# A graph network on one Trainium2 core: the message loops' local part with a table of three bf16 pieces, one-hots before the total, and edge weights from another pass

## The chip, the core and the metric

The kernel runs on one core of one Trainium2 chip, as one launch. The metric is the time of that launch on the device in microseconds. The kernel before took 5302.28 us, the median of three runs (5294.98 to 5319.15).

The core has five engines that run their own instruction streams and meet at semaphores: TensorE (PE, with its weight loads shown as PEld), VectorE (DVE), ScalarE (ACT), GpSimd (POOL) and SyncE (SP). PE writes only to PSUM, which has eight banks. POOL issues the indirect DMAs (gathers), SP the plain ones.

## The reference

There are 3125 nodes of 128 features and 50,000 edges (`src`, `dst`, a type in 0 to 5, and 64 edge features). Four graph layers follow each other, each added to its input and normalised:

```python
# layer 0, twice: mean over incoming edges of x[src], two products
agg = segment_sum(x[src], dst) / max(deg, 1);  out = agg @ Wl.T + b + x @ Wr.T
# layer 1, two rounds of messages in both directions
h_src, h_dst = node_emb[src], node_emb[dst]
m_fwd = mlp(concat([h_src, edge_emb, h_dst]))     # added at dst
m_bwd = mlp(concat([h_dst, edge_emb, h_src]))     # added at src
# layer 2: mean per (node, edge type), a product per type
mean = segment_sum(x[src], dst * 6 + type) / max(cnt, 1)
# layer 3: sum over incoming edges, one product
h = x + segment_sum(x[src], dst)
```

The weight of an edge in layer 2 is one over the count of edges with its type into its target node. The kernel calls it `cw`.

## The kernel before

The edges are first sorted by target block of 128 nodes (25 blocks, `NB`) and source block, into 432 chunks of 128 edges (`NCH`), with padding. Then six loops run over the chunks. Each has 27 bodies of 16 chunks, worked in 8 pairs of chunks (`PAIRS`).

**Linear passes** (`Linear`: a, b, c, d; about 794 to 1335, 1457 to 2002, 4050 to 4655 and 4720 to 5264 us). POOL gathers 128 source rows per chunk (L667), two gathers a pair, into a ring of 8 pairs. DVE makes a one-hot matrix of the targets of each chunk (L1170). PE multiplies it with the gathered rows (L1667), and DVE adds the result to the block's sums (L1158). Pass a also counts types per node; their reciprocals are in `icnt`. Pass c weights each edge with `cw`.

**Message loops** (`Message`, one per layer; about 2060 to 2822 and 3045 to 3806 us). Before each one PE makes the table of both projections of all nodes, 256 fp32 columns per node, in 13 groups (L1758); ACT copies it to `lt` (L870), and SP stores it for the gathers. In the loop the work of a pair n is:

- DVE: `hot(n+2)` makes the one-hots (L1221), `half_total(n)` adds gathered rows and edge part (L1232), `total(n)` adds the local part from PSUM (L1245), `add(n)` adds the sums to the block (L1158).
- PE: `turned(n)` transposes the one-hots (L1677), `local_part(n)` multiplies the turned one-hots with the target block's rows of `lt` (L1684), `sums(n)` multiplies the one-hots with the hidden rows (L1701). An fp32 matmul appears as two records.
- ACT: `turned_out(n)` copies the turned one-hots from PSUM (L876), `relu(n)` makes the hidden rows (L884).
- POOL gathers the table rows for a pair of the next body once `total` of that pair is done. It also needs the index list of that half body, which DVE copies (L1153) after the adds of the fourth pair and at the end of the body.
- SP loads the edge parts (L544) and stores the backward messages (L550), half a body at a time.

The order on each engine is written out by hand. PE goes through `turned(n+1)`, `local_part(n)`, `sums(n-1)`; DVE through `total(n)`, `hot(n+2)`, `half_total(n+1)`, `add(n-1)`; ACT through `turned_out(n+1)`, `relu(n-1)`. At the top of a body PE and DVE load the 16 block numbers of its chunks into registers. PE and DVE need them for the table's and the sums' addresses.

In the first layer only, PE also multiplies the turned one-hots with `icnt` (L1697, 6 columns a chunk), and DVE multiplies with the one-hot of the type (L1254) and sums to `cw` (L1261). After each loop a backward pass gathers the stored messages (L716).

Most tensors lie in one array, `arena`, cut by hand; tiles of different stages share room.

## Time and profile before

| | |
|---|---|
| median of 3 runs | 5302.28 us (5294.98 to 5319.15) |
| the profiled execution, time | 5336.5 us |
| its span | 5334.7 us |
| PE busy | 3540.4 us, 66% |
| POOL busy | 3141.2 us, 59% |
| DVE busy | 2637.6 us, 49% |
| ACT busy | 996.4 us, 19% |
| PE weight loads | 2750.0 us, 52% |
| mean granted PE clock | 0.70 of full speed |

### The profile page before, as it was taken

Reading aid. Unit: us, or ns where it says so; the run is one execution under the profiler, and the core shown is the slowest. Engines: PE = TensorE matmul, PEld = TensorE weight load, DVE = VectorE, ACT = ScalarE, POOL = GpSimd, SP = SyncE. Lnnn points to the kernel's source line nnn. Section 1 sums busy time; section 2 is a strip of 40 time slices with the busy share of each in tenths; the row PEclk is TensorE's granted clock in tenths of the full one; section 3 lists DMA queues with packets and bytes.
Section 4 is the critical chain, followed back from the end, with each engine's and each line's share of the span. In section 5 each row is a group of like instructions: output and inputs, shape, how many; then the busy total and the mean of one; then the engine's idle time right before and its main releaser. Section 6 shows DMA issues by size and latency. Waiting matters only on the chain.

```text
span 5334.7 us, 79634 instructions
## 1 busy us (share of the span) xinstructions
PE 3540.4 (66%) x16960; PEld 2750.0 (52%) x16961; DVE 2637.6 (49%) x8890; ACT 996.4 (19%) x2388; POOL 3141.2 (59%) x3298
## 2 busy tenths in 40 slices
PE   6876648888844447778877777777689444334444
PEld 4665537777633335666656544444566333323333
DVE  6333346665243435777764366666442444454433
ACT  2321210000100003222226522222463000000001
POOL 1077777777177763555556455555551777657772
PEclk9998975555555558888888988888896555555555
DMA  4043432223211144666576566666762222411123
GB/s 112 5 128 132 133 109 52 53 53 50 27 52 52 52 47 110 155 154 155 152 139 174 138 157 155 155 153 155 140 161 87 53 52 53 43 49 52 52 53 31
DMA packets 471920, 511.49 MB, mean 96 GB/s; under 512 B 117733, under 2 KB 383134, under 8 KB 471727
## 3 DMA queue, kind: packets, MB, share of 16 engines
q0 software_dynamic: 138144, 348.28, 27.2%
q1 hardware_dynamic: 333712, 162.40, 12.6%
q8 instruction: 35, 0.57, 0.0%
q14 instruction: 29, 0.24, 0.0%
HBM read 368.30 MB, written 142.14 MB: 96 GB/s over the span
## 4 chain that ended last, share of the span: by engine, by line
PE 37%; issue 18%; POOL 17%; DMA 13%; DVE 8%; DVEq 3%; ACT 2%; POOLq 1%; SPq 0%; ACTq 0%
POOL arena L667 9%; PE psum L1684 8%; PE psum L1667 8%; POOL records L661 7%; PE psum L1677 3%; DMA arena<-table_x,gather_index_ring 3%; PE psum L1664 3%; DMA arena<-table_h,gather_index_ring 3%; PE psum L1701 3%; DMA arena<-table_y,gather_index_ring 3%; DMA arena<-backward_messages,run_of_lane 2%; DVE arena L1221 2%; PE psum L1642 2%; DVE arena L1158 2%; PE psum L1640 2%
## 5 line engine op out<-in xcount | busy, mean ns | idle before, releaser
L1667 PE MATMUL psum<-arena 128*128 128x128 f32 x3456 | 1107.6, 463 | 923.1 <-DMA arena<-table_x,gather_index_ring 340.6
L1158 DVE TENSOR_TENSOR arena<-arena,psum 128x128 f32 (+1 forms) x2844 | 818.2, 288 | 1253.3 <-PE psum L1667 982.7
L1667 PEld LDWEIGHTS psum<-arena 128*128 128x128 f32 x3456 | 835.8, 324 | 1096.5 <-DVE arena L1158 798.5
L667 POOL DMA_INDIRECT arena<-table_uw,gather_index_ring x864 | 830.4, 961 | 754.1 <-DVE arena L1245 369.4
L1684 PE MATMUL psum<-arena 128*128 x1728 | 573.3, 462 | 0.0
L667 POOL DMA_INDIRECT arena<-table_y,gather_index_ring x432 | 408.5, 946 | 261.6 <-DMA table_y<-arena 113.7
L667 POOL DMA_INDIRECT arena<-table_h,gather_index_ring x432 | 410.4, 950 | 234.3 <-issue 111.5
L661 POOL DMA_INDIRECT records<-arena,sort_index_ring x392 | 380.5, 971 | 258.3 <-DVE arena L1058 140.2
L667 POOL DMA_INDIRECT arena<-table_x,gather_index_ring x432 | 409.9, 949 | 197.2 <-issue 108.5
L667 POOL DMA_INDIRECT arena<-x_in_rows,gather_index_ring x432 | 422.2, 977 | 142.7 <-issue 116.9
L1677 PE MATMUL psum<-ident,arena 128*128 128x128 f32 x868 | 221.3, 344 | 319.3 <-DVE arena L1221 195.8
L1245 DVE TENSOR_TENSOR arena<-arena,psum 128x512 f32<-128x512 f32 x432 | 297.5, 689 | 232.4 <-PE psum L1684 224.8
L740 ACT ACTIVATE arena<-psum 128x512 f32<-128x512 f32 (+1 forms) x91 | 47.7, 556 | 1905.9 <-PE psum L1625 1770.7
L1701 PE MATMUL psum<-arena 128*128 128x128 f32 x1728 | 376.8, 326 | 31.9 <-ACT arena L884 22.8
L1684 PEld LDWEIGHTS psum<-arena 128*128 128x128 f32 x1728 | 357.3, 230 | 71.0
L1170 DVE TENSOR_SCALAR arena<-iota,dst_local 128x128 f32<-128x128 f32 x1302 | 318.7, 296 | 116.3 <-issue 116.2
L876 ACT ACTIVATE arena<-psum 128x256 f32<-128x256 f32 x434 | 166.7, 384 | 1077.7 <-PE psum L1677 1077.7
L716 POOL DMA_INDIRECT arena<-backward_messages,run_of_lane x252 | 249.2, 989 | 151.9 <-DMA backward_messages<-arena 70.4
L1725 PE MATMUL psum<-arena 128*128 128x128 f32 x2016 | 284.0, 292 | 75.7 <-ACT arena L761 52.7
L1701 PEld LDWEIGHTS psum<-arena 128*128 128x128 f32 x1728 | 274.9, 210 | 99.7 <-DVE arena L1158 88.3
L1677 PEld LDWEIGHTS psum<-ident,arena 128*128 128x128 f32 x868 | 105.1, 164 | 403.5 <-DVE arena L1221 266.6
L1232 DVE TENSOR_TENSOR arena<-arena 128x512 f32<-128x512 f32 x432 | 296.3, 686 | 30.0 <-DMA arena<-table_uw,gather_index_ring 25.8
(263 smaller groups left out, 4931.1 us busy)
## 6 DMA issues: line engine op xcount, KB each, us to landing
backward_messages<-arena SPq DMA_DIRECT2D x108, 516.0 KB, 4.9
arena<-records SPq DMA_DIRECT2D x108, 512.0 KB, 4.0
arena<-table_uw,gather_index_ring POOLq DMA_INDIRECT x864
arena<-ea_in_rows SPq DMA_DIRECT2D x98, 128.0 KB, 2.4
table_y<-arena SPq DMA_DIRECT2D x25, 384.0 KB, 2.3
arena<-x_in_rows,gather_index_ring POOLq DMA_INDIRECT x432
arena<-table_h,gather_index_ring POOLq DMA_INDIRECT x432
arena<-table_y,gather_index_ring POOLq DMA_INDIRECT x432
```

Of the source, the lines that this page charges most:

```text
L661: pool.indirect_dma_start(out=rec_dram, out_offset=bass.IndirectOffsetOnAxis(ap=srow[:, e:e + 1], axis=0), in_=staging[:, e, :], in_offset ...
L667: pool.indirect_dma_start(out=gat_sb[:, n, k, 0:wide], out_offset=None, in_=rows, in_offset=bass.IndirectOffsetOnAxis(ap=gring[:, 2 * n + ...
L716: pool.indirect_dma_start(out=hb_in[:, g % BACK_GROUPS, :], out_offset=None, in_=hb_runs, in_offset=bass.IndirectOffsetOnAxis(ap=run_idx[: ...
L1158: dve.tensor_tensor(slot, slot, ps, ALU.add).then_inc(p_added, 1)
L1170: last = dve.tensor_scalar(onehot[:, n % 4, k, :], iota128[:, :], dloc[:, bass.ds(col, 1)], cw[:, bass.ds(col, 1)] if p.weighted else None ...
L1232: dve.tensor_tensor(pre[:, n % 2, :, :].rearrange("p k (d f) -> p k d f", d=2), gat_sb[:, n, :, :].rearrange("p k (d f) -> p k d f", d=2), ...
L1245: dve.tensor_tensor(pre[:, n % 2, :, :], pre[:, n % 2, :, :], pre_ps[n % 4][:, :].rearrange("p (k f) -> p k f", k=2), ALU.add).then_inc(L. ...
L1667: last = pe.matmul(sum_ps[n % 2][:, k * 256:k * 256 + D], onehot[:, n % 4, k, :], gat_sb[:, n, k, 0:D], start=True, stop=True)
L1677: last = pe.transpose(tr_ps[n % 2][:, k * P:(k + 1) * P], onehot[:, n % 4, k, :], ident[:, :])
L1684: last = pe.matmul(pre_ps[n % 4][:, k * 2 * D:(k + 1) * 2 * D], ot_sb[:, n % 4, k * P:(k + 1) * P], lt[:, bass.ds(blks[2 * n + k], 1), :]. ...
L1701: last = pe.matmul(sum_ps[n % 2][:, k * D:(k + 1) * D], onehot[:, n % 4, k, :], hid[:, n, k, 0:D], start=True, stop=True)
L1725: last = pe.matmul(banks[g][:, 0:D], back_hot[:, (2 * g + e // 2) % 7, e % 2, :], hb_rows[:, g, e, 0:D], start=e == 0, stop=e == RUN - 1)
```

## The change

The kernel changes in four places.

1. **The table in three bf16 pieces.** ACT copies each group of the table twice, to `lt` (fp32) and to `high_piece` (bf16). DVE then makes two more pieces by `split_table`: the rest after the high piece, rounded to bf16, and the rest after that. `local_part` multiplies the turned one-hots, now bf16, with all three pieces and accumulates in PSUM. A one-hot picks one row, so the three pieces add up to the fp32 row.
2. **Order on DVE.** `hot(n+2)` stands before `total(n)`.
3. **Edge weights.** `icnt` is looked up in linear pass b. There PE turns the one-hots, ACT copies them out, and DVE makes `cw`. The first message loop has none of it any more.
4. **Room.** `types1h` moves into the arena, where the low piece lies later; the high and middle pieces use two node tiles. `lt` stays, as the source for the store and the split.

```diff
+        low_piece = take(NB * D).bitcast(BF16).rearrange("p (b f) -> p b f", b=NB)
+        types1h = arena[:, top[0] - NB * D:top[0]][:, 0:NCHX * TYPES].rearrange("p (c t) -> p c t", t=TYPES)
+        high_piece, mid_piece = (flat_words(node).bitcast(BF16).rearrange("p (b f) -> p b f", b=NB) for node in (nB, nC))
+        pieces = [high_piece, mid_piece, low_piece]
+        rest = pre.rearrange("p n k f -> p n (k f)")
+        ot_bf = ot_sb.rearrange("p n f -> p (n f)").bitcast(BF16)[:, 0:4 * 2 * P].rearrange("p (n f) -> p n f", n=4)
...
-        pass_b = Linear("b", 1, h1_dram, srcidx, stored=STORED)
+        pass_b = Linear("b", 1, h1_dram, srcidx, weights=True, stored=STORED)
...
+            def indicator_out(p, n, count):
+                act.wait_ge(p.turned, count + 1)
+                act.wait_ge(p.mm, START + count - 3)
+                act.activation(ot_sb[:, n % 4, :], tr_ps[n % 2][:, 0:2 * P], ACT.Copy).then_inc(p.turned_out, 1)
+
+            indicator_out(pass_b, 0, 0)
+            with act.Fori(0, ITERS) as i:
+                for n in range(PAIRS):
+                    indicator_out(pass_b, n + 1, i * PAIRS + (n + 1))
...
                     act.activation(lt[:, 2 * g:2 * g + n, :].rearrange("p b f -> p (b f)"),
+                                   banks[g % 4][:, 0:n * 2 * D], ACT.Copy).then_inc(high_out, 1)
+                    act.activation(high_piece[:, 2 * g:2 * g + n, :].rearrange("p b f -> p (b f)"),
                                    banks[g % 4][:, 0:n * 2 * D], ACT.Copy).then_inc(st.out, 1)
...
-                    act.activation(ot_sb[:, n % 4, :], tr_ps[n % 2][:, 0:2 * P], ACT.Copy)\
+                    act.activation(ot_bf[:, n % 4, :], tr_ps[n % 2][:, 0:2 * P], ACT.Copy)\
...
+                    if p.weights:
+                        dve.wait_ge(p.c6, START + i * BODY + 2 * n)
+                        dve.tensor_tensor(c6, sum_ps[n % 2].rearrange("p (k f) -> p k f", k=2)[:, :, D:ACCW],
+                                          types1h[:, bass.ds(i * BODY + 2 * n, 2), :], ALU.mult).then_inc(p.c6, 1)
+                        dve.wait_ge(p.c6, START + i * BODY + (2 * n + 1))
+                        dve.tensor_reduce(cw[:, bass.ds(i * BODY + 2 * n, 2)], c6, AX_X, ALU.add).then_inc(p.c6, 1)
...
+                ahead = 2 if p.weights else 1
...
-                        hot(i, n + 1)
+                        hot(i, n + ahead)
...
+                        hot(i, n + 2)
                         total(i, n)
-                        hot(i, n + 2)
...
+            def split_table(L):
+                st = S[f"uw{L.m}"]
+                for g in range(st.groups):
+                    b = slice(2 * g, min(2 * g + 2, NB))
+                    left = rest[:, g % 2, 0:len(range(NB)[b]) * 2 * D].rearrange("p (b f) -> p b f", f=2 * D)
+                    dve.wait_ge(st.out, st.out0 + g + 1)
+                    link(dve.tensor_tensor(left, lt[:, b, :], high_piece[:, b, :], ALU.subtract))
+                    link(dve.tensor_copy(mid_piece[:, b, :], left))
+                    dve.tensor_tensor(low_piece[:, b, :], left, mid_piece[:, b, :], ALU.subtract).then_inc(split_out, 1)
+                dve.wait_ge(split_out, (L.m + 1) * st.groups)
+
             for L in layers:
-                dve.wait_ge(S[f"uw{L.m}"].out, S[f"uw{L.m}"].end)
+                split_table(L)
                 message(L)
...
+                def indicator(n, count):
+                    pe.wait_ge(p.onehot, count + 1)
+                    pe.wait_ge(p.turned_out, START + (count - 1))
+                    for k in range(2):
+                        last = pe.transpose(tr_ps[n % 2][:, k * P:(k + 1) * P], onehot[:, n % 4, k, :], ident[:, :])
+                    last.then_inc(p.turned, 1)
...
+                    blks = block_numbers(i) if p.weights else None
                     for n in range(PAIRS):
+                        if p.weights:
+                            indicator(n + 1, i * PAIRS + (n + 1))
+                            pe.wait_ge(p.turned_out, START + i * PAIRS + (n + 1))
...
+                            if p.weights:
+                                pe.matmul(sum_ps[n % 2][:, k * 256 + D:k * 256 + ACCW],
+                                          ot_sb[:, n % 4, k * P:(k + 1) * P],
+                                          icnt[:, bass.ds(blks[2 * n + k], 1), :].rearrange("p a t -> p (a t)"),
+                                          start=True, stop=True)
...
-                        last = pe.matmul(pre_ps[n % 4][:, k * 2 * D:(k + 1) * 2 * D],
-                                         ot_sb[:, n % 4, k * P:(k + 1) * P],
-                                         lt[:, bass.ds(blks[2 * n + k], 1), :].rearrange("p a f -> p (a f)"),
-                                         start=True, stop=True)
+                        for at, piece in enumerate(pieces):
+                            last = pe.matmul(pre_ps[n % 4][:, k * 2 * D:(k + 1) * 2 * D],
+                                             ot_bf[:, n % 4, k * P:(k + 1) * P],
+                                             piece[:, bass.ds(blks[2 * n + k], 1), :].rearrange("p a f -> p (a f)"),
+                                             start=at == 0, stop=at == 2)
...
-                        if L.m == 0:
-                            if k == 0:
-                                pe.wait_ge(L.c6, START + i * BODY + 2 * (n - 1))
-                            pe.matmul(sum_ps[n % 2][:, 256 + k * TYPES:256 + (k + 1) * TYPES],
-                                      ot_sb[:, n % 4, k * P:(k + 1) * P],
-                                      icnt[:, bass.ds(blks[2 * n + k], 1), :].rearrange("p a t -> p (a t)"),
-                                      start=True, stop=True)
...
+                pe.wait_ge(split_out, (L.m + 1) * TABLE_GROUPS)
```

The counting of `c6` and the two DVE instructions of the old place in `add` (L1251 to L1255, L1259 to L1261) are removed as well.

## Rows read from the trace of the kernel before

**Rows 1.** Stretches: from:to and length, then busy us by engine (x records).
```profile
core 0: us, PE busy (x) PEld busy (x) DVE busy (x) ACT busy (x) POOL busy (x), PEclk, DMA share, GB/s
2107.00:2762.00 655.00, 524.95 (x2689) 402.64 (x2688) 475.16 (x1632) 175.86 (x384) 371.67 (x384) 0.86 0.62 153
3090.00:3745.00 655.00, 464.06 (x1920) 321.10 (x1919) 433.34 (x1248) 175.81 (x384) 365.14 (x384) 0.83 0.62 153
1500.00:1980.00 480.00, 225.50 (x754) 174.92 (x755) 189.88 (x803) 0.00 (x0) 363.57 (x383) 0.50 0.23 52
830.00:1330.00 500.00, 437.69 (x1928) 390.44 (x1928) 299.55 (x1302) 0.00 (x0) 380.25 (x388) 0.50 0.28 52
0.00:133.00 133.00, 87.42 (x1089) 57.00 (x1091) 82.14 (x120) 36.10 (x46) 26.41 (x58) 1.00 0.40 112
```

**Rows 2.** Stretches near the end of the first message loop, columns as in 1.
```profile
2758.00:2765.00 7.00, 6.61 (x35) 5.24 (x36) 5.81 (x21) 2.03 (x5) 3.31 (x4) 0.88 0.90 77
2800.00:2807.00 7.00, 0.00 (x0) 0.00 (x0) 0.00 (x0) 0.00 (x0) 0.00 (x0) 0.55 0.95 123
```

**Rows 3.** Timeline, second message loop, full clock: start, us, engine, line, operation.
```profile
3418.48 0.71 PE L1701 MATMUL psum<-arena 128*128 128x128 f32 x4
...
3418.51 0.69 DVE L1245 TENSOR_TENSOR arena<-arena,psum 128x512 f32<-128x512 f32 x1 [0.37 <-PE psum L1684]
...
3419.12 0.48 DVE L1221 TENSOR_SCALAR arena<-iota,dst_local 128x128 f32<-128x128 f32 x2
...
3419.51 0.69 DVE L1232 TENSOR_TENSOR arena<-arena 128x512 f32<-128x512 f32 x1
...
3419.65 0.44 PE L1677 MATMUL psum<-ident,arena 128*128 128x128 f32 x2 [0.47 <-DVE arena L1221]
...
3419.96 1.13 PE L1684 MATMUL psum<-arena 128*128 x4
...
3420.11 0.71 DVE L1158 TENSOR_TENSOR arena<-arena,psum 128x128 f32 x2
...
3421.19 0.69 DVE L1245 TENSOR_TENSOR arena<-arena,psum 128x512 f32<-128x512 f32 x1 [0.28 <-PE psum L1684]
```

**Rows 4.** Timeline, second message loop, the seam between two bodies.
```profile
3402.05 0.69 DVE L1245 TENSOR_TENSOR arena<-arena,psum 128x512 f32<-128x512 f32 x1 [0.37 <-PE psum L1684]
...
3406.57 0.68 PE L1677 MATMUL psum<-ident,arena 128*128 128x128 f32 x2 [2.33 <-issue]
```

**Rows 5.** Timeline of TensorE, first message loop, half clock, one pair.
```profile
2399.61 0.69 PE L1677 MATMUL psum<-ident,arena 128*128 128x128 f32 x2 [1.33 <-DVE arena L1221]
...
2400.09 1.92 PE L1684 MATMUL psum<-arena 128*128 x4
...
2401.80 0.43 PE L1697 MATMUL psum<-inv_type_count,arena 128*128 x2
...
2403.50 0.64 PE L1677 MATMUL psum<-ident,arena 128*128 128x128 f32 x2
```

**Rows 6.** Timeline of TensorE in the sort, bf16 matmuls, full clock.
```profile
63.66 0.61 PE L1515 MATMUL psum<-arena 64*128 64x128 bf16 x4
...
64.53 0.28 PE L1515 MATMUL psum<-arena 64*128 64x128 bf16 x1
...
64.75 0.29 PE L1514 MATMUL psum<-arena 128*128 128x128 bf16 x1
```

**Rows 7.** Timeline, table of the first message layer and start of its loop.
```profile
2045.85 0.60 ACT L870 ACTIVATE arena<-psum 128x512 f32<-128x512 f32 x1 [1.28 <-PE psum L1758]
...
2056.25 0.24 DVE L1153 COPY gather_index_ring<-src_rows 128x8 int32<-128x8 int32 x2 [26.06 <-ACT arena L870]
...
2063.15 1.91 PE L1684 MATMUL psum<-arena 128*128 x4
...
2063.26 0.94 POOL L667 DMA_INDIRECT arena<-table_uw,gather_index_ring  x1 [76.85 <-DMA table_uw<-arena]
...
2068.13 0.69 DVE L1245 TENSOR_TENSOR arena<-arena,psum 128x512 f32<-128x512 f32 x1
```

**Rows 8.** Groups of instructions: line, engine, operation | busy us, mean ns.
```profile
L1145 DVE CAST y_rows<-arena 128x432 int32<-128x432 f32 x1 | 0.4, 384 | 0.0
```

More of the change, by code:

```diff
@@ L63 @@
 ACCW = D + TYPES
-ARENA = 36900
+ARENA = 39100
 GROUPS = -(-NB // 4)
@@ L146, in gnn_kernel @@
         yidx = sb("y_rows", [P, NCHX], I32)
-        types1h = sb("types_onehot", [P, NCHX, TYPES])
         invdeg = sb("inv_degree", [P, NB])
@@ L211, in gnn_kernel, with flat_words @@
         look_sum = pad_row
+        def flat_words(node):
+            return node.rearrange("p b f -> p (b f)")
         top[0] = 0
@@ L371, in gnn_kernel, with __init__ @@
         class Linear:
-            def __init__(self, name, number, rows_dram, index, counts=False, weighted=False, stored=0):
+            def __init__(self, name, number, rows_dram, index, counts=False, weighted=False, weights=False,
+                         stored=0):
                 self.gathered0 = number * PER_PASS
                 self.rows, self.index, self.counts, self.weighted = rows_dram, index, counts, weighted
+                self.weights = weights
+                if weights:
+                    self.turned, self.turned_out = sem(name + "_turned"), sem(name + "_turned_out")
+                    self.c6 = sem(name + "_c6")
                 self.stored = stored
@@ L405, in __init__ @@
                 self.added = sem(f"m{m}_added")
-                self.c6 = sem(f"m{m}_c6")
                 self.b_added = sem(f"b{m}_added")
@@ L458, in tiles_in_bank @@
             return tiles_of(r)[4 * (b // 2):4 * (b // 2) + 4]
+        high_out, split_out = sem("high_piece_taken"), sem("table_split")
         norm_mean = sem("norm_mean")
@@ L468, in gnn_kernel @@
             counters += [p.added, p.mm]
+        counters += [pass_b.turned_out, pass_b.c6]
         for L in layers:
-            counters += [L.added, L.mm, L.c6, L.relu, L.summed, L.turned_out, L.b_mm, L.b_added, *L.b_onehot.values()]
+            counters += [L.added, L.mm, L.relu, L.summed, L.turned_out, L.b_mm, L.b_added, *L.b_onehot.values()]
         counters += stored_half
@@ L1200, in linear @@
                 hot(0, 0)
+                ahead = 2 if p.weights else 1
+                if p.weights:
+                    hot(0, 1)
                 with dve.Fori(0, ITERS) as i:
@@ L1250, in add @@
                     dve.wait_ge(L.mm, START + i * PAIRS + (n + 1))
-                    if L.m == 0:
-                        dve.wait_ge(L.c6, START + i * BODY + 2 * n)
-                        dve.tensor_tensor(c6, sum_ps[n % 2][:, 256:256 + 2 * TYPES].rearrange("p (k t) -> p k t", k=2),
-                                          types1h[:, bass.ds(i * BODY + 2 * n, 2), :], ALU.mult).then_inc(L.c6, 1)
                     for k in range(2):
@@ L1258, in add @@
                                   sum_ps[n % 2][:, k * D:(k + 1) * D])
-                    if L.m == 0:
-                        dve.wait_ge(L.c6, START + i * BODY + (2 * n + 1))
-                        dve.tensor_reduce(cw[:, bass.ds(i * BODY + 2 * n, 2)], c6, AX_X, ALU.add).then_inc(L.c6, 1)
                 for h in range(2):
@@ L1654, in linear @@
                     pe.wait_ge(counts_clear, 1)
+                def indicator(n, count):
[5 more added lines that the diff above has]
+                if p.weights:
+                    indicator(0, 0)
                 with pe.Fori(0, ITERS) as i:
+                    blks = block_numbers(i) if p.weights else None
                     for n in range(PAIRS):
+                        if p.weights:
+                            indicator(n + 1, i * PAIRS + (n + 1))
+                            pe.wait_ge(p.turned_out, START + i * PAIRS + (n + 1))
                         pe.wait_ge(p.onehot, i * PAIRS + (n + 1))
@@ L1666, in linear @@
                                           .rearrange("p a t -> p (a t)"), start=True, stop=True)
+                            if p.weights:
+                                pe.matmul(sum_ps[n % 2][:, k * 256 + D:k * 256 + ACCW],
+                                          ot_sb[:, n % 4, k * P:(k + 1) * P],
+                                          icnt[:, bass.ds(blks[2 * n + k], 1), :].rearrange("p a t -> p (a t)"),
+                                          start=True, stop=True)
                             last = pe.matmul(sum_ps[n % 2][:, k * 256:k * 256 + D], onehot[:, n % 4, k, :],
@@ L1669, in linear @@
                         last.then_inc(p.mm, 1)
+                if p.weights:
+                    pe.wait_ge(p.turned_out, START + NCH // 2 + 1)
             def message(L):
@@ L1693, in sums @@
                     for k in range(2):
-                        if L.m == 0:
-                            if k == 0:
-                                pe.wait_ge(L.c6, START + i * BODY + 2 * (n - 1))
-                            pe.matmul(sum_ps[n % 2][:, 256 + k * TYPES:256 + (k + 1) * TYPES],
-                                      ot_sb[:, n % 4, k * P:(k + 1) * P],
-                                      icnt[:, bass.ds(blks[2 * n + k], 1), :].rearrange("p a t -> p (a t)"),
-                                      start=True, stop=True)
                         last = pe.matmul(sum_ps[n % 2][:, k * D:(k + 1) * D], onehot[:, n % 4, k, :],
```

## The prediction

> **What bounds the kernel now.** I began with the table of stretches [rows 1], because the busy shares of the whole span mix phases with different limits. It separates three kinds of loop. The gather-and-sum loops of the linear passes run with POOL issuing a gather every 1.25 us without a break (383 in 480 us); 16 gathers a loop body make 20.0 us, and PE is busy for less than half of that. The two message loops are another case: in 655 us each issues 384 gathers, so 24 bodies of 16 chunks take 27.3 us each, while POOL would need 20.0. So neither POOL nor, at 433 to 475 of 655 us, DVE fills them. The order of the instructions in one pair of chunks tells what does [rows 3]. The total (L1245) starts at 3418.51, the one-hots (L1221) of the pair after next at 3419.12, the transposes (L1677) that wait for them at 3419.65, the table matmuls (L1684) at 3419.96, and the next total, waiting for these, at 3421.19. That ring, total 0.61, one-hots 0.53, transposes 0.31, table matmuls and their drain 1.23, is the whole 2.68 us of a pair. DVE's own work in it is 0.61 for the total, 0.39 for the one-hots, 0.60 for the half total, 0.71 for the two adds: 2.31 us. DVE and PE wait for each other in turn. A body adds a seam [rows 4]: from its last total to the first transpose of the next body 4.5 us pass, 2.3 of them PE idle on its own register loads (the block numbers), and PE resumes at its lower clock.
>
> One part of the loops has another limit. Near the end of the first message loop, in stretches with the DMA engines busy 0.90 to 0.95 of the time, nothing else runs in the last of them [rows 2]. The padding chunks' gathers and one slow store set the time there, for about 50 us, some two bodies. What is saved per pair can't shorten that, so I count 25 bodies of 27 in each layer.
>
> **The change, part by part.** *One-hots ahead of the total.* The next transposes no longer wait for the total; the ring is cut, and what is late next is DVE itself: 2.31 us a pair by the same rows, for which I take 2.35 [rows 3]. PE needs 0.31 + 1.0 (four table records with a spacing of 0.25) + 0.71 (four sum records) = 2.0 us of the same pair, ACT 0.92 [rows 1]. The add that DVE issues last belongs to the pair before, whose sums end some 2.1 us after its total, against 3.5 us at which DVE comes to it: hidden, with 1.4 us to spare. The one-hots stand past the total in DVE's queue, in time in which it waited for PE.
>
> *Three bf16 pieces.* Two fp32 table matmuls (four records) become six bf16 ones of the same 256 columns. The lower clock first. There a pair's four fp32 records take 1.71 us [rows 5], 0.214 per 256 columns if a record is two passes; bf16 of that width isn't in the trace. Bounds: 0.21 from this stream, and 0.32 if each also pays the 0.11 by which the accumulating 128-column pieces of the sort are further apart (0.22) than four plain ones in 0.61 (0.11 each) [rows 6]. I take 0.23, near the stream, because the columns are 256 and not 128: 1.38 us in place of 1.71. At the full clock 0.11 for 128 columns plus 0.06 for 128 more gives 0.17, six 1.0 us, what the fp32 records take now; the bounds are 0.11 and 0.27. So the pieces pay only where the clock is low, and even there PE has 0.48 (transposes) + 1.38 + 0.86 (sums, half of 1.71 for half the columns) = 2.72 us a pair. ACT writes the turned one-hots as bf16 at unchanged size: nothing.
>
> *The body after it*, in us from its first transpose: first total at 0.48 + 1.38 + 0.2 of drain = 2.1; second 1.8 later (DVE's 0.39 + 0.61 + 0.60 and the wait for PE); third after a PE pair at the low clock, 2.72; then five at 2.35. The last total is at 18.4, with the ring copies 18.7, and the seam of 4.5 stays: 23.2 us against 27.3. Saving 4.1 x 50 bodies = 205 us. With more luck in the start the body is 22.7 (230 us); with no gain from the pieces, the first three totals lie at 2.5, 4.6, 7.7 and the body is 24.0 (165 us). POOL's 20.0 us are below all of these.
>
> *Edge weights move to the second linear pass.* It removes four small matmul records per pair of the first layer's PE work and two small DVE operations, both beside other work there once the pieces are in (the two layers have the same 27.3 now, though only one has them [rows 1]): nothing. It adds to pass b, per pair, two transposes, four small records, one ACT copy, two DVE operations of 12 elements, and the block numbers on PE. At the lower clock of this pass [rows 1] transposes, small records and sums take 0.48 + 1.70 = 2.18 us [rows 5], eight pairs 17.5, with 2.3 us of loads 19.8, against POOL's 20.0: PE just keeps up and its work is hidden by the gathers. Pass a, whose PE is busy 438 of 500 us, also keeps POOL's pace. DVE is 40% busy there. The list copies for which POOL waits come up to 1 us later in a body, behind PE's longer pair; whether POOL notices is in the upper bound. I take +3 us for 27 bodies; if PE ends at 21.0 a body, +27; not below 0, since the gathers' issue stays.
>
> *The split of the table.* Per layer ACT writes 13 groups twice (0.60 each, so the first group is ready at 2047.1 and they come each 1.25), and DVE makes two subtractions of 512 columns (0.69 each, by the half total's row [rows 3]) and a copy, nearest row the cast of 432 columns in 0.38 [rows 8], thus 0.43. With waits on itself 1.8 us a group, 22.4 for 12.5 groups: DVE comes to its list copies at 2069.5, not 2056.25 [rows 7]. Behind the split in DVE's queue stand those lists, for which POOL's gathers wait (they also pass the table's stores, which end some 5 us later as each is released by ACT's second copy; they end at about 2068, before POOL's lists, and are covered), then the clearing of the sums and the one-hots, for which PE waits. Before, the first table matmuls started 6.9 us after the lists and the first total could have come 8.9 after them, but waited for the gathers until 2068.13. Now it comes at 2069.5 + 8.9 - 0.3 = 2078.1: +10 us a layer, +20 in all (16 to 28, the larger if DVE's copy costs 0.69).
>
> **Sum.** -205 + 3 + 20 = -182 us. The profiled execution took 5336.5 us (span 5334.7), so 5154 for one like it; it lies 34 us above the median of the runs, 5302.3, and against that the forecast is 5120. Its own range is 5088 to 5192 (savings of 230 and 165, costs of 16 and 55).
>
> **The rivals.** (1) *PE stays at the low clock through the body.* For it: pass a, with PE busy 88% of the time, is granted 0.50 throughout, while the message loops, less busy at 71 to 80%, get 0.83 to 0.86 [rows 1]; so busy share alone doesn't bring the clock, and the change makes the PE work lighter. Against it: that loop's records are short ones of 6 and 25 columns, and here 256-column ones follow with smaller gaps. Then a pair costs 2.72, the seam with its slow last sums 5.2, and a body 2.1 + 1.8 + 6 x 2.72 + 5.2 = 25.4 us: -95 + 23 = -72, 5230. Chance 0.12. The Trainium skill, "TensorE: Matmul & The Clock Gate" (Part 4: PE-mode transpose), says that transposes don't count as work for the clock gate; by that rule the message loop has less counted work than its busy time says, and this rival, 5230, is what it would give.
>
> (2) *The other side: the same low clock with dear pieces.* Write p for a bf16 piece at the low clock. The body is 14.4 + 48 p, and the costs of 23 us are earned back only if it is under 26.8, so p = 0.26 us decides. With p = 0.32, the upper bound above, it is 29.8: +125 + 23 = +148, 5450. For it speaks the 0.22 spacing of accumulating pieces [rows 6]; against it that fp32 records, which also accumulate, show a spacing of 0.25 at 256 columns at full clock. Chance 0.06.
>
> (3) *Dear pieces at the full clock.* With 0.27 each PE's pair is 0.31 + 1.62 + 0.62 (the sum records without their drain) = 2.55 us and PE is the bound; the body, with the low clock's 0.32 at its start, is 25.5: -90 + 23 = -67, 5235. Chance 0.08.
>
> (4) *Gathers late.* A list made after the fourth pair releases 16 gathers, 20 us, and a landing. With the landing L after issue two bodies can't be shorter than 39.7 + L: L of 6 us costs nothing, 10 us makes a body of 24.9 and 5203. The DMA engines are at 0.62 now and go to about 0.73. Chance 0.08.
>
> (5) *The order does it all and bf16 nothing* (the change then isn't what it says): body 24.0, 5160; it lies in the forecast's range, which with it has 0.66.
>
> **How the numbers follow.** Forecast 0.66, rivals 0.12, 0.06, 0.08, 0.08. The range 5085 to 5240 takes in the forecast with its bounds and rivals 1, 3 and 4, and leaves out rival 2 and the tails. A difference under 0.5% (27 us) can't be told from none. Faster 0.90, same 0.03 (rival 2 with p close to 0.26), slower 0.07.
>
> **What would show it.** Totals 2.3 to 2.4 us apart at the full clock with DVE without a gap, and 384 gathers in about 557 us, show the cut ring; a granted clock of 0.50 through whole bodies shows rivals 1 and 2; totals waiting for L1684's successor show rival 3, half totals waiting for a gather rival 4. The spacing of the bf16 records at each clock is read directly. Pass b should still take 20 us a body with POOL issuing without a break. The first gather of each layer should be some 7 us later relative to the table's first ACT copy, the first total some 10 us. The forecast fails if the seam grows or the DMA-bound end takes more than two bodies.

## The result and the profile after

| | before | after |
|---|---|---|
| median | 5310.72 us (4 runs, 5294.98 to 5326.14) | 5125.10 us (4 runs, 5099.64 to 5126.93) |
| profiled execution, time and span | 5336.5, 5334.7 us | 5126.93, 5125.2 us |
| mean granted PE clock | 0.70 | 0.69 |

The ratio is 0.9631, interval 0.9605 to 0.9657: 186 us less. The forecast was 5120, with a range of 5085 to 5240.

Between the two profiled executions the difference is 209.5 us, as that of before lay above its median. It lies where it was looked for. The first message loop takes 633.2 us from its first to its last total, against 749.7; the second 632.8 against 746.7: together -230.4. The way from the table's first ACT copy to the first total grew by 9.9 and 10 us. Everything after the last total is unchanged (1533.0 against 1534.2 us).

The stretches of the changed kernel that answer to [rows 1]; the first two lie in the message loops, the third in pass b:

```profile
core 0: us, PE busy (x) PEld busy (x) DVE busy (x) ACT busy (x) POOL busy (x), PEclk, DMA share, GB/s
2120.00:2640.00 520.00, 379.33 (x2177) 265.11 (x2176) 397.03 (x1181) 166.26 (x363) 372.25 (x366) 0.84 0.75 183
2984.00:3550.00 566.00, 414.57 (x2381) 289.57 (x2379) 433.29 (x1288) 181.42 (x396) 399.22 (x395) 0.84 0.75 182
1500.00:1980.00 480.00, 448.84 (x1914) 400.59 (x1914) 258.10 (x1200) 73.87 (x192) 362.98 (x385) 0.50 0.22 52
```

In the loops DVE is now busy for 76% of the time (73 and 66% in [rows 1]), at the same granted clock. Pass b has PE at 448.84 instead of 225.50 us busy, and POOL still issues 385 gathers in 480 us. The body, measured as the mean of the first 22 full bodies between two seams, went from 27.31 and 27.29 us to 22.86 and 22.93.

The timeline of the first message loop, from the full clock over a seam into the next body; it answers to [rows 3], [rows 4] and [rows 5]:

```profile
2500.34 0.68 DVE L1280 TENSOR_TENSOR arena<-arena,psum 128x512 f32<-128x512 f32 x1
...
2502.16 0.48 DVE L1256 TENSOR_SCALAR arena<-iota,dst_local 128x128 f32<-128x128 f32 x2
...
2502.55 0.68 DVE L1280 TENSOR_TENSOR arena<-arena,psum 128x512 f32<-128x512 f32 x1
...
2503.07 0.86 PE L1744 MATMUL psum<-arena 128*128 x6
...
2510.60 0.69 DVE L1267 TENSOR_TENSOR arena<-arena 128x512 f32<-128x512 f32 x1 [0.56 <-DMA arena<-table_uw,gather_index_ring]
...
2512.23 0.68 DVE L1280 TENSOR_TENSOR arena<-arena,psum 128x512 f32<-128x512 f32 x1
...
2517.06 0.69 PE L1736 MATMUL psum<-ident,arena 128*128 128x128 f32 x2 [2.65 <-issue]
...
2517.54 1.49 PE L1744 MATMUL psum<-arena 128*128 x6
...
2519.13 0.69 DVE L1280 TENSOR_TENSOR arena<-arena,psum 128x512 f32<-128x512 f32 x1 [0.28 <-PE psum L1744]
2519.39 1.49 PE L1744 MATMUL psum<-arena 128*128 x6
...
2520.70 1.22 PE L1754 MATMUL psum<-arena 128*128 128x128 f32 x4
2520.99 0.69 DVE L1280 TENSOR_TENSOR arena<-arena,psum 128x512 f32<-128x512 f32 x1 [0.18 <-PE psum L1744]
...
2523.40 0.69 DVE L1280 TENSOR_TENSOR arena<-arena,psum 128x512 f32<-128x512 f32 x1
```

The one-hots (L1256) stand ahead of the total (L1280), and the totals at the full clock come 2.2 to 2.3 us apart without an idle time in front of them: the ring is cut and DVE is the limit. The last pair of the body is the exception: its half total (L1267) at 2510.60 has waited 0.56 us for a gather, and the total behind it, the last before the seam, comes at 2512.23. The six bf16 records (L1744) take 0.86 us with their drain where the four fp32 ones took 1.13. The seam is 4.83 us. After it the first total comes 2.07 us behind the first transpose, the next ones 1.86 and 2.41 later.

The start of the loop, answering to [rows 7]: ACT's two copies of a table group, DVE's split of it, then the lists and the first gather.

```profile
2049.91 0.60 ACT L894 ACTIVATE arena<-psum 128x512 f32<-128x512 f32 x1 [1.28 <-PE psum L1812]
...
2051.03 0.69 DVE L1421 TENSOR_TENSOR arena<-arena 128x512 f32<-128x512 f32 x1 [17.24 <-ACT arena L896]
...
2051.76 0.43 DVE L1422 CAST arena<-arena 128x512 bf16<-128x512 f32 x1
...
2052.22 0.69 DVE L1423 TENSOR_TENSOR arena<-arena 128x512 bf16<-128x512 f32 x1
...
2052.83 0.69 DVE L1421 TENSOR_TENSOR arena<-arena 128x512 f32<-128x512 f32 x1
...
2072.52 0.42 DVE L1421 TENSOR_TENSOR arena<-arena 128x256 f32<-128x256 f32 x1
2072.98 0.29 DVE L1422 CAST arena<-arena 128x256 bf16<-128x256 f32 x1
...
2073.76 0.24 DVE L1179 COPY gather_index_ring<-src_rows 128x8 int32<-128x8 int32 x2
...
2074.73 0.94 POOL L681 DMA_INDIRECT arena<-table_uw,gather_index_ring  x1 [83.90 <-DVE gather_index_ring L1179]
...
2082.14 0.69 DVE L1280 TENSOR_TENSOR arena<-arena,psum 128x512 f32<-128x512 f32 x1 [1.78 <-PE psum L1744]
```

A group takes DVE 1.8 us and the first total comes 32.2 us after the first ACT copy, against 22.3 in [rows 7]. From 256 to 512 columns the subtraction grows by 0.27 (0.42 to 0.69) and the copy by 0.14 (0.29 to 0.43). The Trainium skill, "VectorE: DVE Perf Modes" (The perf-mode tier table), gives a one-source fp32 copy twice the rate of a two-source operation; these rows agree.

### The profile page after: what moved, and what is told of

It is laid out like the page before. It is cut to its first block, busy times and chain, and to the rows that moved or that the text cites. A ratio compares the mean times of both kernels' runs of the same rounds, so it can differ in the third digit from the quotient of the medians.

```text
span 5125.2 us, 85285 instructions
## 1 busy us (share of the span) xinstructions
PE 3589.5 (70%) x18258; PEld 2826.5 (55%) x18259; DVE 2678.8 (52%) x8970; ACT 1089.9 (21%) x2631; POOL 3187.7 (62%) x3298
## 4 chain that ended last, share of the span: by engine, by line
PE 32%; POOL 19%; issue 18%; DMA 13%; DVE 11%; DVEq 4%; ACT 2%; POOLq 1%; ACTq 0%; SPq 0%
PE psum L1724 11%; POOL arena L681 10%; POOL records L675 7%; DMA arena<-table_x,gather_index_ring 3%; DMA arena<-table_uw,gather_index_ring 3%; PE psum L1716 3%; DVE arena L1184 3%; DMA arena<-table_y,gather_index_ring 3%; DVEq L1187 2%; DMA arena<-backward_messages,run_of_lane 2%; PE psum L1720 2%; PE psum L1680 2%; PE psum L1678 2%; PE psum L1698 2%; POOL arena L730 2%
## 5 line engine op out<-in xcount | busy, mean ns | idle before, releaser
L1724 PE MATMUL psum<-arena 128*128 128x128 f32 x3456 | 1184.3, 472 | 629.1 <-DMA arena<-table_x,gather_index_ring 322.8
L1724 PEld LDWEIGHTS psum<-arena 128*128 128x128 f32 x3456 | 872.0, 328 | 744.8 <-DVE arena L1184 539.8
L681 POOL DMA_INDIRECT arena<-table_uw,gather_index_ring x864 | 876.1, 1014 | 508.4 <-issue 233.0
L1754 PE MATMUL psum<-arena 128*128 128x128 f32 x1728 | 340.9, 325 | 186.2 <-ACT arena L910 174.7
L1744 PE MATMUL psum<-arena 128*128 x2592 | 464.0, 322 | 0.0
L1754 PEld LDWEIGHTS psum<-arena 128*128 128x128 f32 x1728 | 254.1, 212 | 280.9 <-DVE arena L1184 237.5
L1744 PEld LDWEIGHTS psum<-arena 128*128 128x128 bf16 x2592 | 290.2, 112 | 109.1 <-issue 3.1
L902 ACT ACTIVATE arena<-psum 128x256 bf16<-128x256 f32 x434 | 166.3, 383 | 810.3 <-PE psum L1736 806.6
L1779 PE MATMUL psum<-arena 128*128 128x128 f32 x2016 | 284.4, 294 | 73.5 <-ACT arena L775 47.4
L1267 DVE TENSOR_TENSOR arena<-arena 128x512 f32<-128x512 f32 x432 | 297.1, 688 | 46.8 <-DMA arena<-table_uw,gather_index_ring 32.1
L1280 DVE TENSOR_TENSOR arena<-arena,psum 128x512 f32<-128x512 f32 x432 | 294.5, 682 | 32.0 <-PE psum L1744 30.7
L1779 PEld LDWEIGHTS psum<-arena 128*128 128x128 f32 x2016 | 253.0, 199 | 105.0 <-ACT arena L775 74.0
```

The costliest lines, as they stand in the source:

```text
L681: pool.indirect_dma_start(out=gat_sb[:, n, k, 0:wide], out_offset=None, in_=rows, in_offset=bass.IndirectOffsetOnAxis(ap=gring[:, 2 * n + ...
L1267: dve.tensor_tensor(pre[:, n % 2, :, :].rearrange("p k (d f) -> p k d f", d=2), gat_sb[:, n, :, :].rearrange("p k (d f) -> p k d f", d=2), ...
L1280: dve.tensor_tensor(pre[:, n % 2, :, :], pre[:, n % 2, :, :], pre_ps[n % 4][:, :].rearrange("p (k f) -> p k f", k=2), ALU.add).then_inc(L. ...
L1724: last = pe.matmul(sum_ps[n % 2][:, k * 256:k * 256 + D], onehot[:, n % 4, k, :], gat_sb[:, n, k, 0:D], start=True, stop=True)
L1744: last = pe.matmul(pre_ps[n % 4][:, k * 2 * D:(k + 1) * 2 * D], ot_bf[:, n % 4, k * P:(k + 1) * P], piece[:, bass.ds(blks[2 * n + k], 1), ...
L1754: last = pe.matmul(sum_ps[n % 2][:, k * D:(k + 1) * D], onehot[:, n % 4, k, :], hid[:, n, k, 0:D], start=True, stop=True)
```

## The experiments

All ratios are to the kernel before, run on the same chip. "Body" is the mean of full bodies or the distance between SP's edge loads, in the profiled execution.

**e1: the order alone.** The kernel before with two lines exchanged.

```diff
-                        total(i, n)
                         hot(i, n + 2)
+                        total(i, n)
```

> The kernel before with one edit: in the message loops the one-hots stand before the total; fp32 table, edge weights where they were. My theory (the ring through DVE and PE was the limit, and cutting it gives most of the gain): the second loop's body goes from 27.3 to 24.0 us, the first loop's, where DVE and PE still have the edge-weight work, to 26.4; together -105 us. Rival (the bf16 pieces make the gain, order alone little): both bodies within 1 us of 27.3, at most -40 us.

Measured: 5145.52 us, ratio 0.9693 (0.9671 to 0.9716): -168. Theory right, size too small. The second layer's body is 22.7 us instead of 24.0; the first layer's, which still has the edge weights in it, 25.5 instead of 26.4. Its loop takes 695.1 us, the second 627.6. The first loop's pair on DVE in the timeline:

```profile
2409.27 0.68 DVE L1245 TENSOR_TENSOR arena<-arena,psum 128x512 f32<-128x512 f32 x1
...
2410.57 0.17 DVE L1254 TENSOR_TENSOR arena<-psum,types_onehot 128x12 f32<-128x12 f32 x1
2410.71 0.72 DVE L1158 TENSOR_TENSOR arena<-arena,psum 128x128 f32 x2
2411.35 0.16 DVE L1261 TENSOR_REDUCE edge_weight<-arena 128x12 f32 x1
...
2411.92 0.68 DVE L1245 TENSOR_TENSOR arena<-arena,psum 128x512 f32<-128x512 f32 x1
```

The totals are 2.65 us apart, and DVE has no gap in this pair: the two operations of the edge weights (L1254, L1261) and this half's list copy stand in it. In other pairs DVE also waits for PE's sums before L1254, 66 times and 35.0 us in 500 us, the ends of the bodies included.

**e2: everything but the order.** The changed kernel with the same two lines put back.

> The changed kernel with the total back before the one-hots. The changed kernel's trace has six bf16 records in 0.75 us at the full clock and 1.31 at half, against 1.0 and 1.71 of the four fp32 ones, and they are part of the ring: body 27.3 - 2.3 = 25.0 us in both loops, minus 120 + 20 (split) + 4 (linear pass b) = -96 us against the kernel before. Rival, the step of the prediction by which pieces are worth nothing at the full clock: body 26.4, -22 us.

Measured: 5229.76 us, ratio 0.9837 (0.9812 to 0.9862): -84; bodies of about 25.3. Its timeline at the full clock shows the old ring, a little shorter:

```profile
2401.18 0.69 DVE L1280 TENSOR_TENSOR arena<-arena,psum 128x512 f32<-128x512 f32 x1 [0.19 <-PE psum L1744]
...
2401.78 0.48 DVE L1256 TENSOR_SCALAR arena<-iota,dst_local 128x128 f32<-128x128 f32 x2
...
2402.32 0.44 PE L1736 MATMUL psum<-ident,arena 128*128 128x128 f32 x2 [0.28 <-DVE arena L1256]
...
2402.63 0.93 PE L1744 MATMUL psum<-arena 128*128 x6
...
2403.66 0.69 DVE L1280 TENSOR_TENSOR arena<-arena,psum 128x512 f32<-128x512 f32 x1 [0.18 <-PE psum L1744]
```

2.48 us a pair, against 2.68 in [rows 3]: the 0.2 us are the table records' (0.93 against 1.13). Where the ring holds, each tenth on it counts. The step of the prediction that gave the pieces nothing at the full clock would have left the body at 26.4, so e2 speaks against it.

**e3: order and edge weights, no pieces.** The changed kernel with the float32 table multiplied, without split and second copy.

```diff
-                split_table(L)
+                dve.wait_ge(S[f"uw{L.m}"].out, S[f"uw{L.m}"].end)
...
-                        for at, piece in enumerate(pieces):
-                            last = pe.matmul(pre_ps[n % 4][:, k * 2 * D:(k + 1) * 2 * D],
-                                             ot_bf[:, n % 4, k * P:(k + 1) * P],
+                        last = pe.matmul(pre_ps[n % 4][:, k * 2 * D:(k + 1) * 2 * D],
+                                         ot_sb[:, n % 4, k * P:(k + 1) * P],
```

> The changed kernel with the fp32 table in place of the pieces: no split, no second ACT copy, one fp32 matmul per chunk. Order and moved edge weights stay. My theory: both bodies 24.0 us, -172 + 4 = -168 us against the kernel before; the pieces are then worth under 1.1 us a body and cost 20 us of split. Rival (pieces carry the gain): less than half of the full change's -186.

Measured: 5099.19 us, ratio 0.9587 (0.9567 to 0.9606): -214. It beats the full change by 26 us. Bodies 22.91 and 22.76, as with the pieces. The start of one body:

```profile
3207.29 0.67 DVE L1278 TENSOR_TENSOR arena<-arena,psum 128x512 f32<-128x512 f32 x1
...
3211.82 0.69 PE L1734 MATMUL psum<-ident,arena 128*128 128x128 f32 x2 [2.36 <-issue]
...
3214.32 0.69 DVE L1278 TENSOR_TENSOR arena<-arena,psum 128x512 f32<-128x512 f32 x1 [0.46 <-PE psum L1741]
...
3216.14 0.73 PE L1751 MATMUL psum<-arena 128*128 128x128 f32 x4
...
3216.45 0.69 DVE L1278 TENSOR_TENSOR arena<-arena,psum 128x512 f32<-128x512 f32 x1 [0.45 <-PE psum L1741]
...
3218.68 0.68 DVE L1278 TENSOR_TENSOR arena<-arena,psum 128x512 f32<-128x512 f32 x1
```

The first two totals lie 2.50 and 4.63 us behind the first transpose, as the prediction had them. The third was to come at 7.7 and came at 6.86: the sums at 3216.14 already take 0.73 and not 1.22 us, so the full clock is there 4.3 us after the first transpose.

**e4: the edge weights alone.** The kernel before with the look-up moved to pass b; only the room of the tensors is as in the changed kernel.

> The kernel before with the edge weights looked up in the second linear pass, nothing else of the change. My theory: the ring hides them in the first message loop, its body stays 27.3 us, pass b costs 3 to 4 us more: +4 us. Rival (the removed PE and DVE work was on the path): the first loop's body 0.5 to 1 us shorter, -13 to -25 us.

Measured: 5313.81 us (10 runs), ratio 0.9993 (0.9979 to 1.0006). Nothing, as priced. But e1 to e3 is the same edit, with the ring cut, and there it gives 46 us: the first loop goes from 695.1 to 636.7. e4 also gives the pieces a partner in the old order: from e4 to e2, which differ in nothing else, the pieces take 84 us off, the split included. From e3 to the full change they add 26.

**e5: the split made and not used.** The changed kernel makes the three pieces but multiplies the float32 table.

> The changed kernel with the split of the table and ACT's second copy still made, but the loops multiply with the fp32 table. Theory: bodies as in the order-and-move run (22.7 us), split +10 us a layer as in the changed kernel's trace: 5099 + 20 = 5119 us, about the changed kernel's time, so that the pieces bring nothing in the loop. Rival (the pieces do shorten the loop, and the split hides it): 5140 us or more.

Measured: 5121.92 us, ratio 0.9655 (0.9623 to 0.9686), against 5099.19 without the split. The split costs 23 us by the medians (the traces have 10 a layer), and multiplying three pieces instead of the float32 table changes nothing that can be measured (5125.1).

**e6: one piece.** Only the high piece is multiplied; the middle and low ones are left out of the local part.

```diff
-                        for at, piece in enumerate(pieces):
+                        for piece in pieces[:1]:
...
-                                             start=at == 0, stop=at == 2)
+                                             start=True, stop=True)
```

> The changed kernel with only the high piece multiplied: the middle and low pieces are made but left out of the local part. PE's table work falls to a third. Theory (PE is off the path at the full clock, and at the low clock less work for PE is paid by a later rise of the clock): bodies 22.5 to 23.1 us, within 15 us of the changed kernel's 5125. Rival (the table matmuls are still on the path where the clock is low): 0.87 us less in each of two or three pairs of a body, 2 us a body, -100 us.

Measured: 5217.35 us, ratio 0.9834 (0.9802 to 0.9866). Less work, and 92 us slower; neither theory had that. The stretches of both loops, and a pair in the timeline:

```profile
2150.00:2600.00 450.00, 310.73 (x1164) 221.72 (x1164) 325.53 (x946) 133.76 (x292) 318.26 (x292) 0.50 0.64 169
3100.00:3500.00 400.00, 275.28 (x1031) 195.93 (x1029) 288.41 (x837) 118.87 (x259) 274.77 (x259) 0.50 0.65 169
```

```profile
3212.05 1.22 PE L1754 MATMUL psum<-arena 128*128 128x128 f32 x4 [0.64 <-ACT arena L910]
...
3213.06 0.64 PE L1736 MATMUL psum<-ident,arena 128*128 128x128 f32 x2
3213.49 0.63 PE L1744 MATMUL psum<-arena 128*128 x2
3213.73 0.38 ACT L902 ACTIVATE arena<-psum 128x256 bf16<-128x256 f32 x1 [1.81 <-PE psum L1736]
...
3214.01 0.62 ACT L910 ACTIVATE arena<-arena 128x512 f32<-128x512 f32 x1
...
3214.76 1.22 PE L1754 MATMUL psum<-arena 128*128 128x128 f32 x4 [0.64 <-ACT arena L910]
```

The granted clock is 0.50 (1.2 GHz) in both loops, where it is 0.84 after the full change. PE's sums of one pair start 2.71 us after those of the pair before, through a ring of its own: transposes, ACT's copy and relu, sums.

**e8: one piece, and the seam filled.** Four float32 matmuls of 256 columns, whose result nobody reads, in the standstill of PE.

```diff
                     sums(i, PAIRS - 1, blks)
+                    for _ in range(4):
+                        pe.matmul(tr_ps[1][:, 0:256], ident[:, :],
+                                  wca[:, L.m, :, :].rearrange("p k f -> p (k f)"), start=True, stop=True)
```

> The kernel with one piece in the local part (e6; the mid and low pieces are left out of it), and at the end of each message body of 16 chunks four further float32 matmuls of 256 columns on TensorE, whose result nobody reads, in the 4.8 us in which it else stands. If e6 is slower because TensorE, with too little to do, stays at a granted clock of 0.50, and the standstill between two bodies is what lacks work, the clock in the loops rises from 0.50 to above 0.80, the body goes from 24.7 back to about 22.7 and the time from 5217 to 5110 to 5125. If the clock counts the whole body's work rather than the gap, it stays at 0.50 and the time at 5217 or up to 20 us above. If e6 is slow for another reason than the clock, the clock rises and the body stays at 24.7.

Measured: 5117.21 us, ratio 0.9624 (0.9594 to 0.9655): 100 us faster than e6 by adding work. The same two stretches:

```profile
2150.00:2600.00 450.00, 324.41 (x1420) 238.19 (x1419) 345.35 (x1022) 145.05 (x316) 326.72 (x316) 0.71 0.72 183
3100.00:3500.00 400.00, 286.48 (x1243) 210.29 (x1242) 303.07 (x894) 126.18 (x275) 289.11 (x277) 0.70 0.71 181
```

The clock rose to 0.71 and 0.70, less than the 0.80 expected, and the time came back. e6 was slow by its clock.

**e10 and e11: the seam filled in the full change and in e3.** The same four matmuls.

> The changed kernel with the four further matmuls at the end of each message body (as in e8). If the pieces brought nothing because the lighter TensorE work holds the low clock longer after the standstill (5 to 6 us of a body of 22.8 against 4.3 with the float32 table), the clock in the loops rises from 0.84 to above 0.93 here, each of 50 bodies gets shorter by 0.3 to 0.6 us and the time is 5095 to 5110 against 5125. If VectorE alone sets the body, clock or not, the time stays within 8 of 5125.

> The same four matmuls in the kernel of e3 (float32 table, one-hots first, weights moved; 5099). As e9 stands 16 below e7, 5083 is expected. The difference of e10 to e11 is then what the pieces cost with the clock up in both: 22 to 26 (the split and the second copy, as in e5) if the local part has no weight in the body, under 10 if the bf16 local part does make the body shorter once the clock is the same.

Measured: e10 5089.01 us, ratio 0.9578 (0.9562 to 0.9594), 36 less than the full change; e11 5082.69, ratio 0.956 (0.9544 to 0.9576), 16 less than e3. e10's first loop, and a seam of its second:

```profile
2150.00:2600.00 450.00, 347.54 (x2095) 248.62 (x2093) 347.56 (x1043) 146.92 (x320) 334.89 (x324) 0.95 0.76 189
```

```profile
3211.93 0.68 DVE L1280 TENSOR_TENSOR arena<-arena,psum 128x512 f32<-128x512 f32 x1
...
3213.94 1.89 PE L1769 MATMUL psum<-node_to_table,ident 128*128 128x256 f32 x8
3216.45 0.43 PE L1736 MATMUL psum<-ident,arena 128*128 128x128 f32 x2 [0.61 <-issue]
...
3218.46 0.68 DVE L1280 TENSOR_TENSOR arena<-arena,psum 128x512 f32<-128x512 f32 x1
```

PE comes out of the seam at the full clock: transposes 0.43 instead of 0.69. The bodies are 22.32 and 22.33 us (e10), 22.39 and 22.42 (e11). The difference of e10 to e11 is 6 us by the medians, which meets the "under 10" of the expectation; but the two intervals are each 17 us wide, and the bodies differ by only 0.08 us, some 4 us over 50. The split's 10 us a layer stand in both traces (first ACT copy to first total 32.2 and 22.5 us). So the pieces do not pay at the full clock either; whether they cost 6 us, as the medians say, or 16, as split and bodies of the traces say, stays open.

**e7: the padding's rows apart.** e3, with the blank records that fill up the chunks pointing at rows 0 to 223 as their source instead of all at row 0. The result is the same, as no target takes them.

```diff
+            pool.iota(run_blank[:, :, EW:EW + 1], [[P // RUN, RUN], [1, 1]], base=0, channel_multiplier=1,
+                      allow_small_or_imprecise_dtypes=True).then_inc(blanks, 1)
```

> Order and moved edge weights with the fp32 table, and the blank records carry source row 0 to 223 (lane plus 32 per slot of a run) in place of row 0 for all; they count nowhere, so the result is the same. Theory: the slow stretch at the end of each loop, where the DMA engines are over 0.9 busy, comes from the padding's gathers all reading one row; apart, each of six loops loses 12 to 17 us of it: 5099 - 80 = 5020 us. Rival (the stretch has another cause, such as the chunks' count or the store): 5099 us.

Measured: 5014.51 us, ratio 0.9457 (0.942 to 0.9495), 85 less than e3. In e3 the last gather of pass b is a link of the chain of waits, and near the end of its first message loop there is a stretch with the DMA engines busy and nothing else running, as in [rows 2]:

```profile
1988.01 12.40 DMA arena<-table_h,gather_index_ring
```

```profile
2690.00:2697.00 7.00, 0.00 (x0) 0.00 (x0) 0.00 (x0) 0.00 (x0) 0.00 (x0) 0.55 0.80 104
```

Neither is there in e7, and the longest gather in its chain takes 6.23 us. Its loops take 614.5 and 610.8 us instead of 636.7 and 627.4, and the part after the last total 1512.3 instead of 1533.0; the rest of the 85 us lies ahead of the first total, which comes at 2030 us in e7 and at 2039 to 2082 in the other kernels' executions. Gathers of one same row by all lanes are what made the end of each pass slow.

**e9: both.** e7 with the seam filled.

> The kernel of e7 (float32 table, weights moved, one-hots first, blank records apart; 5014.5) with the same four matmuls at the end of each message body. If the low clock at the start of each body still costs time (the first pairs at low clock are paid with about 4.8 us from the last total to the first transpose and slower transposes after it), each of 50 bodies gets up to 1 us shorter: 4965 to 5005. If the full-clock pairs, bound by VectorE at 2.3 us, are all that is left, the time stays at 5014 within 10. If the added matmuls stand in front of the transposes of the next body, it gets slower by up to 1.5 x 50 = 75: 5090.

Measured: 4998.19 us, ratio 0.9396 (0.9374 to 0.9419); clock 0.97 in both loops. It is the fastest of all, 127 us below the changed kernel.

## Why the prediction came out right, and which steps of it did not

The total was 5 us off, and that it came so close is luck: the terms of the order and of the pieces were off by some 50 and 40 us, one each way, and cancelled. By medians:

| step | forecast | measured |
|---|---|---|
| order and moved weights, float32 table | -165 + 3 | -214 (e3) |
| pieces in the body | -40 | 0 (e5 against after) |
| split, both layers | +20 | +23 (e3 to e5) |
| sum | -182 | -186 |

(The parts measured add up to -191; they come from other runs than the whole, and 5 us is within their intervals.)

**The ring** was read rightly: DVE and PE waited for each other, the order cuts it, and DVE's own 2.3 us a pair is next. e1 and e2 show it from both sides.

**"With no gain from the pieces ... the body is 24.0"** failed. It is 22.8 (e3). Its terms, 7.7 + 5 x 2.35 + 0.3 + 4.5, add up to 24.25 to begin with. The price of the third total, 7.7, held the low clock for one pair too long: in the median of 22 full bodies of e3's first loop it comes at 6.86. The five pairs behind it, list copies included, take 11.4 us and not 12.05. So the float32 body had 1.4 us more to give than its terms say.

**"So the pieces pay only where the clock is low"**, -0.8 us a body, failed as a step. The spacings were right at the low clock: six records end 0.218 us apart (2519.39 to the sixth's successor at 2520.70), forecast 0.23. At the full clock they are even better than "what the fp32 records take now": 0.74 us of weight loads for the six (from 2503.00), against 1.0. In the old order that is worth 84 us (e4 to e2); in the new one the body stays the same.

The traces show where it goes. The pieces do make the start of a body shorter, because DVE waits for PE in its first pairs also after the cut (0.77 us ahead of e3's first two totals, 0.47 with the pieces, on average over the first loop's bodies). In the median of its 22 full bodies the totals of the full change lie 2.07, 6.49, 15.52 and 18.28 us behind the first transpose (the first, third, seventh and eighth), those of e3 2.50, 6.86, 16.01 and 18.27. The lead of 0.4 us holds up to the seventh total, as DVE sets these pairs in both kernels, and it is gone at the eighth. Ahead of this one DVE waits before the half total, mostly for the last pair's gather (the line at 2510.60): 0.42 us a body in the full change and 0.10 in e3, and 0.35 against 0.04 in the second loop. The gather is also a link of the chain of waits in 13 bodies of the full change's first loop, with 4.9 to 5.9 us each, and in 8 of e3's. So behind the ring stood two limits close together, DVE and the gathers, and neither has a use for a faster PE. This is read from the traces; no run with faster gathers tests it.

The clock has at most a small part in it. By the granted clock, the full level comes 5.3 us after the first transpose with the pieces and 4.6 without, on average. The fill takes the low clock away from both kernels and gives the pieces' kernel more (36 against 16 us), which is what a longer low clock would do; but even then the bodies are equal within 0.09.

**Edge weights priced at "nothing"** in the first layer: right as the edit stands alone (e4) and in the sum only because the body used for both layers was the second's. Behind the cut ring the same edit is worth 46 us (e1 to e3). In e1's timeline the two DVE operations take 0.21 us of a pair, 0.14 to the next instruction for the one and 0.07 for the other, which makes 1.7 of the 2.6 us by which its body is longer than e3's; the remaining 0.1 to 0.3 us of its 2.6 to 2.8 us pairs is list copies and short waits for PE, whose sums come later there. A price of nothing holds for one order of edits.

**Pass b, +3:** its gathers took 569.8 us from first to last in the kernel before and 566.3 in e1, and 570 to 575 in the eleven profiled executions with the weights in it: about +4. POOL's issue did hide PE's 94%. **The split, +10 a layer:** +9.9 and +10, with the copy at 0.43.

**The DMA-bound end, "some two bodies":** each loop became 116.5 and 113.9 us shorter, at 4.4 us a body 26 bodies' worth and not 25. Its cause was not the store but the padding's gathers, and it could be taken out whole (e7).

**Rival 1, the low clock throughout**, did not come, though a low clock throughout is real: e6 has it. With one piece TensorE is granted 0.50, with three 0.84, and two pieces' work is all that lies between the two runs. That e6's 5217 is near this rival's 5230 is chance: the rival's pair of 2.72 us was PE's own work with six records, e6's 2.71 is a ring through PE and ACT with two. The Trainium skill, "TensorE: Matmul & The Clock Gate" (Part 4: PE-mode transpose), says that transposes don't count as busy time for the gate in the way of other matmuls; in e6's first loop PE is busy for 311 of 450 us, 94 of them in transposes, and stays at 0.50, which agrees, but no run here tells transposes from other light work. **Rivals 2 and 3** fell with the measured spacings. **Rival 4**, late gathers, appears in a trace of it: DVE waited for a gather 13 times in 520 us, 7.0 us in all, and these waits take the pieces' lead. By its own sum, 39.7 us and a landing, two bodies need an estimated 44.6 to 45.6 us with the chain's 4.9 to 5.9; measured are 45.7 and 45.9, so the kernel stands close to this limit. **Rival 5**, that the order does it all and bf16 nothing, came nearest to the mechanism, though 46 us of the gain are the edge weights' behind the cut ring: it put the time at 5160, and it is the pieces' part of the forecast's 5120 that was wrong, made good by the order's.

## What to carry to other kernels

When two engines wait for each other in turn, count the ring, cut it by order first, and price every other edit against the engine that is next, not against the ring: after the cut a faster PE was worth nothing, and small edge-weight operations on DVE and PE were worth 46 us. Look then for the limit after the next one too: here the gathers stood right behind DVE. Work taken from TensorE in a loop with standstills can cost the clock; look at the granted clock of the stretch, and consider filling the standstill. Point padding at different rows.

## What was not expected of the hardware

- Leaving out two of three pieces cost 92 us, as the granted clock of both loops went from 0.84 to 0.50; four useless matmuls in a gap of 4.8 us brought 100 us back with a mean clock of only 0.71 (e6, e8).
- The same fill in the full change raised the clock from 0.84 to 0.95 and paid 36 us, though PE was not the bound at the full clock (e10).
- A gather whose lanes all read one row took 12.4 us from issue to landing; with the rows apart the same loops had no such end, and the whole program was 85 us faster (e7).
